# Block attention with q and k as seven block products, scores of one head issued ahead of the values of the next

### What is the reference?

```python
def _moba_forward(hidden_states, Wq, Wk, Wv, Wo):
    q = (hidden_states @ Wq).reshape(B, S, H, D)
    k = (hidden_states @ Wk).reshape(B, S, H, D)
    v = (hidden_states @ Wv).reshape(B, S, H, D)
    ...
    qk = jnp.einsum('bshd,bthd->bhst', q, k) * sm_scale
    ...
    qk = jnp.where(causal, qk, -INF)
    p = jax.nn.softmax(qk, axis=-1)
    o = jnp.einsum('bhst,bthd->bshd', p, v).reshape(B, S, H * D)
    return o @ Wo
...
h = _L0_tok_ref(x, L0_tok_Wq, L0_tok_Wk)
h = h + _L0_attn_ref(_layernorm(h, axis=-1), ...)
h = h + _L0_ffn_ref(_layernorm(h, axis=-1), L0_ffn_w1, L0_ffn_b1, L0_ffn_w2, L0_ffn_b2)
h = h + _L1_attn_ref(_layernorm(h, axis=-1), L1_attn_Wq, L1_attn_Wk, L1_attn_Wv, L1_attn_Wo)
h = h + _L1_ffn_ref(_layernorm(h, axis=-1), L1_ffn_lut, L1_ffn_gate_idx, L1_ffn_up_idx, L1_ffn_down_idx)
```

### Which lines change?

q and k were each a product of a 512-row weight block with 512 tokens. Now the two sequences of a chunk and the two halves of the 512 input features make 2 x 2 blocks, and (q, k) come from seven block products in place of eight, each of two 128-row pieces by 256 tokens. GpSimd forms the four sums of weight blocks (`T1` to `T4`) for two heads at a time, and four sums of tokens (`sum_pool`, once for each chunk, in the feed-forward and the first rounds). VectorE adds the products up in `quad_u2`, `quad_u3`, `quad_u4`, `quad_k` and `quad_q`. The values are made two heads wide in each round, the output is made for two heads at a time, two tiles a round. The scores of a head are issued before the values of the next; the probabilities times values come in the round after. Weights are loaded and split in eight groups in place of four.

```diff
-        def mo_q(pe, p, s, j, which, between=None):
...
-            pe_project(u, which, k_ps if which else q_ps,
-                       lambda i, kt: halves(slot, which)[i][:, kt * CH + j * P:kt * CH + j * P + P],
-                       lambda i, kt: tokT[i][:, kt, c * CH:c * CH + CH], between)
...
-        def mo_pe(pe, p, s, j, nround, nstep, rcond, scond):
-            if (rcond) is not False:
-                mo_q(pe, *nround, 0)
-            if s > 0 or j > 0:
-                mo_pv(pe, *last_of(p, s, j))
...
-                mo_q(pe, *nround, 1)
-                if (scond) is not False:
-                    mo_v(pe, *nstep, j)
...
-                mo_out(pe, p, s, j, weight_slot("moba", ((s - 1) % 8) // 4))
-            if (rcond) is not False:
-                pe.wait_ge(prob_lo, p * 32 + 4 * s + j + 1)
-                pe_scores(pe, mo_u(*nround))
...
+        def sum_pool(pool, c, jj):
...
+            ge.tensor_tensor(sum32(0), xb[:, 0, :], xb[:, 1, :], ALU.add)
+            ge.tensor_tensor(sum32(2), xa[:, 0, :], xb[:, 0, :], ALU.subtract).then_inc(sum_pool_done, 1)
+            ge.tensor_tensor(sum32(1), sum32(0), xa[:, 0, :], ALU.subtract).then_inc(sum_pool_done, 1)
+            ge.tensor_tensor(sum32(3), xa[:, 1, :], sum32(1), ALU.subtract).then_inc(sum_pool_done, 1)
...
+        def mo_qk_pool(pool, g):
...
+            ge.tensor_tensor(q0, k0, q0, ALU.subtract)
+            ge.tensor_tensor(k0, k1, k0, ALU.subtract).then_inc(mo_w, 1)
+            ge.tensor_tensor(k1, k1, q0, ALU.subtract).then_inc(mo_w, 1)
+            ge.tensor_tensor(q1, q1, k1, ALU.subtract).then_inc(mo_w, 1)
...
+        def mo_prod(n, x, bank, tokens):
+            s, j = n // 2, n % 2
             g, c = s // 4, s % 4
+            for kt in range(2):
+                for z, (i, y) in enumerate(PASSES):
+                    mm = te.matmul(ps[:, bank, 0:S], mo_set(g, x, i)[:, kt * 2 * P + j * P:kt * 2 * P + j * P + P], tokens(c, y, kt),
+                                   start=(kt == 0 and z == 0), stop=(kt == 1 and z == 2))
+            return mm
...
+        def mo_pe_first(pe, n):
+            if n % 8 == 0:
+                pe.wait_ge(mo_w, qk_ready(n // 8))
+            if n < 8 and n % 2 == 0:
+                c = n // 2
+                pe.wait_ge(sum_in, 64 * c + 64)
+                if c == 3:
+                    pe.wait_ge(ln_done, pe_tiles(48))
+                else:
+                    pe.wait_ge(ln_in, turned(2, c))
+            if n > 0:
+                pe.wait_ge(combined, 5 * n)
+            mo_prod(n, B11, 0, mo_raw(0, 0)).then_inc(prod_ps, 1)
+            mo_prod(n, T1, 3, mo_sum(0)).then_inc(prod_ps, 1)
...
+        def mo_pe_p6(pe, n):
+            mo_prod(n, T2, 1, mo_sum(1)).then_inc(prod_ps, 1)
...
+        def mo_pe_p7(pe, n):
+            mo_prod(n, T3, 2, mo_sum(2)).then_inc(prod_ps, 1)
...
+        def mo_pe_p2(pe, n):
+            pe.wait_ge(p1_copied, n + 1)
+            mo_prod(n, B21, 0, mo_raw(0, 1))
...
+        def mo_pe_p3(pe, n):
+            pe.wait_ge(combined, 5 * n + 1)
+            mo_prod(n, B22, 1, mo_sum(3)).then_inc(k_ps, 1)
...
+        def mo_pe_p4(pe, n):
+            pe.wait_ge(combined, 5 * n + 2)
+            mo_prod(n, T4, 2, mo_raw(1, 1)).then_inc(q_ps, 1)
...
+        def mo_v(pe, n, t):
...
             for kt in range(KT):
                 for z, (x, y) in enumerate(PASSES):
+                    mm = te.matmul(ps[:, mo_v_bank(n), t * S:t * S + S], tokT[x][:, kt, tt * P:tt * P + P], mo_wv(g, y)[:, kt * S:kt * S + S],
                                    start=(kt == 0 and z == 0), stop=(kt == KT - 1 and z == 2))
+            if t == 1:
+                mm.then_inc(mv_ps, 1)
...
+        def mo_out(pe, i):
+            s, tt = i // 4, i % 4
+            g = s // 4
+            if i % 16 == 0:
+                pe.wait_ge(mo_w, wo_ready(g))
+            pe.wait_ge(mo_lo, 2 * s + 2)
+            if i % 2 == 0:
+                pe.wait_ge(mv_lo, min(i // 2 + 5, MO_ROUNDS))
             else:
+                pe.wait_ge(mo_lo, min(i // 2 + 3, mo_outs_lo(i)))
+            if i >= 2:
+                pe.wait_ge(mw_acc, 8 + i - 1)
+            pairs = [(oH[s % 2][j][x][:, tt * P:tt * P + P], mo_wo(g, y)[:, j * D:j * D + D]) for j in range(2) for x, y in PASSES]
+            for z, (x, y) in enumerate(pairs):
+                mm = te.matmul(ps[:, mo_out_bank(i), :], x, y, start=(z == 0), stop=(z == len(pairs) - 1))
+            mm.then_inc(mw_ps, 1)
...
+        def mo_pe(pe, n):
+            new = n < MO_ROUNDS - 1
+            if new:
+                mo_pe_first(pe, n + 1)
+            if n == 0:
+                pe.wait_ge(ff_acc, TPC * (NC - 1) + 2)
+                pe.wait_ge(mv_lo, 1)
+            else:
+                pe.wait_ge(prob_lo, n)
+            pe_scores(pe, MU + n)
+            if new:
+                mo_v(pe, n + 1, 0)
+                mo_v(pe, n + 1, 1)
+                mo_pe_p6(pe, n + 1)
+                mo_pe_p7(pe, n + 1)
+                mo_pe_p2(pe, n + 1)
+            if n > 0:
+                mo_pv(pe, n - 1)
+            if new:
+                mo_pe_p3(pe, n + 1)
+                mo_pe_p4(pe, n + 1)
+            if n in (1, 2):
+                pe.wait_ge(mv_lo, n + 2)
+                ln_pe(pe, 2, NC - 1, 2 * n - 2)
+                pe.wait_ge(mo_lo, n)
+                ln_pe(pe, 2, NC - 1, 2 * n - 1)
+            if n >= 3:
+                mo_out(pe, 2 * (n - 3))
+                mo_out(pe, 2 * (n - 3) + 1)
...
+        def mo_act(act, n):
+            new = n < MO_ROUNDS - 1
+            if new:
+                act_p1(act, n + 1)
+            act_exp_row(act, MU + n, 0)
+            if new:
+                mo_act_v(act, n + 1)
+            act_exp_row(act, MU + n, 1)
+            if n > 0:
+                mo_act_o(act, n - 1)
+            if new:
+                mo_act_k(act, n + 1)
...
+        def quad_u2(dve, n):
+            dve.wait_ge(prod_ps, 4 * n + 3)
+            dve.wait_ge(p1_copied, n + 1)
+            if n > 0:
+                dve.wait_ge(combined, 5 * n - 2)
+            ve.tensor_tensor(part[:, 0, :], ps[:, 1, 0:S], part[:, 1, :], ALU.add).then_inc(combined, 1)
...
+        def quad_u3(dve, n):
+            dve.wait_ge(prod_ps, 4 * n + 4)
+            dve.wait_ge(combined, 5 * n + 1)
+            if n > 0:
+                dve.wait_ge(q_split, MU + n)
+            ve.tensor_tensor(part[:, 2, :], ps[:, 2, 0:S], part[:, 0, :], ALU.add).then_inc(combined, 1)
...
+        def quad_u4(dve, n):
+            dve.wait_ge(combined, 5 * n + 2)
+            if n > 0:
+                dve.wait_ge(k_split, MU + n)
+            ve.tensor_tensor(k_sum.rearrange("p (b t) -> p b t", b=2), part[:, 0:3:2, :],
+                             ps[:, 3, 0:S].rearrange("p (b t) -> p b t", b=1).to_broadcast([P, 2, S]), ALU.add).then_inc(combined, 1)
...
+        def quad_k(dve, n):
+            dve.wait_ge(k_ps, MU + n + 1)
+            dve.wait_ge(combined, 5 * n + 3)
+            ve.tensor_tensor(k_sum[:, 0:S], ps[:, 1, 0:S], k_sum[:, 0:S], ALU.add).then_inc(combined, 1)
...
+        def quad_q(dve, n):
+            dve.wait_ge(q_ps, MU + n + 1)
+            ve.tensor_tensor(part[:, 1:3, :], ps[:, 0:3:2, 0:S], part[:, 1:3, :], ALU.add).then_inc(combined, 1)
...
+        def mo_dve(dve, n, chain):
+            if n == MO_ROUNDS - 2:
+                ln_chunk(dve, ln_dve_x, 3, 0)
+            dve_max(dve, MU + n)
+            if n == MO_ROUNDS - 1:
+                mo_dve_last(dve, n, chain)
+                return
+            mo_dve_v(dve, n + 1)
+            dve_norm16_first(dve, n)
+            quad_u2(dve, n + 1)
+            quad_u3(dve, n + 1)
+            quad_u4(dve, n + 1)
+            dve_norm16_low(dve, n)
+            quad_k(dve, n + 1)
+            if n > 0:
+                mo_dve_o(dve, n - 1)
+            quad_q(dve, n + 1)
+            mo_dve_k(dve, n + 1)
+            mo_dve_q(dve, n + 1)
+            if n >= 3:
+                mo_dve_acc(dve, 2 * (n - 3))
+                mo_dve_acc(dve, 2 * (n - 3) + 1)
...
```

More of the change, by code:

```diff
@@ L181, in build @@
         p1_hi = sem("p1_hi")
-        p1T_in = [sem(f"p1T_in{c}") for c in range(NC)]
-        pr_in = [sem(f"pr_in{c}") for c in range(NC)]
+        turned_in = [sem(f"turned_in{c}") for c in range(NC)]
         pt_ps, pt_hi, pt_lo = (sem(x) for x in (
@@ L242, in build, with qk_ready, wv_ready, wo_ready @@
             "h_ps", "g32", "g_hi", "g_lo", "ff_out", "ff_bank", "ff_acc"))
+        prod_ps, p1_copied, combined = (sem(x) for x in (
+            "prod_ps", "p1_copied", "combined"))
+        sum_pool_done, sum_hi, sum_in = (sem(x) for x in (
+            "sum_pool_done", "sum_hi", "sum_in"))
+        mqk_in, mvo_in, mo_w, gl_in = (sem(x) for x in (
+            "mqk_in", "mvo_in", "mo_w", "gl_in"))
+        def qk_ready(g):
+            return 11 * g + 7
+        def wv_ready(g):
+            return 11 * g + 9
+        def wo_ready(g):
+            return 11 * g + 11
```

(172 more changed lines are left out.)

527 lines of the change are left out of this document (284 added, 243 removed).

### What does the profiler show before the change?

How to read it: one execution, slowest core, us unless ns; L and a number is a source line. 1 busy time by engine, 2 the same in 40 slices (tenths; PEclk the granted TensorE clock), 3 DMA queues, 4 the chain that set the end, 5 groups by cost and what they waited for, 6 DMA issues and landing times.

```text
span 2272.3 us, 31138 instructions
## 1 busy us (share of the span) xinstructions
PE 2201.6 (97%) x11802; PEld 1109.8 (49%) x11802; DVE 1616.0 (71%) x3649; ACT 698.4 (31%) x1626; POOL 408.5 (18%) x450
## 2 busy tenths in 40 slices
PE   7889999999999998999999999999999999999999
PEld 5665434444444443444455555555555555444444
DVE  5776899999989887577765555555555577588832
ACT  4554342242221112444343333333333333211111
POOL 5612440000001311541050003101200300410000
PEclk9999999999999999999999999999999999999999
DMA  7623555444314350321231112211311232100001
GB/s 219 166 62 95 184 190 183 150 170 165 126 51 148 125 183 32 87 65 33 68 104 35 35 29 72 68 33 35 103 36 32 69 68 52 61 1 1 1 1 74
DMA packets 209078, 193.83 MB, mean 85 GB/s; under 512 B 156576, under 2 KB 169376, under 8 KB 202784
## 3 DMA queue, kind: packets, MB, share of 16 engines
q1 hardware_dynamic: 206336, 184.50, 28.0%
q0 software_dynamic: 2304, 6.29, 1.0%
q10 hardware_dynamic: 288, 1.05, 0.1%
HBM read 126.80 MB, written 28.84 MB: 68 GB/s over the span
## 4 chain that ended last, share of the span: by engine, by line
PE 75%; DVE 16%; issue 5%; ACT 2%; POOL 1%; DMA 1%; DVEq 0%; SPq 0%; ACTq 0%; POOLq 0%
PE ps L283 13%; PE ps L844 12%; PE ps L1492 10%; PE ps L1295 7%; PE ps L1308 6%; PE ps L703 5%; PE ps L1124 4%; PE ps L856 4%; PE ps L1141 4%; DVE work L1008 2%; PE ps L1333 2%; DVE work L1026 2%; PE ps L297 2%; DVE work L928 1%; DVE work L923 1%
## 5 line engine op out<-in xcount | busy, mean ns | idle before, releaser
L844 PE MATMUL ps<-planes 128*128 128x512 f16 x1224 | 272.1, 381 | 8.6 <-DVE work L916 5.6
L844 PE MATMUL ps<-planes,wa 128*128 128x512 f16 x1080 | 239.5, 381 | 2.2 <-ACT work L882 2.2
L844 PEld LDWEIGHTS ps<-planes 128*128 128x128 f16 x1224 | 119.7, 98 | 152.1 <-DVE work L916 7.5
L893 ACT ACTIVATE work<-work 128x512 f16<-128x512 f32 x64 | 40.3, 630 | 451.1 <-DVE work L932 451.1
L283 PE MATMUL ps<-planes 128*128 128x512 f16 x768 | 177.1, 381 | 0.0
L283 PE MATMUL ps<-planes,wa 128*128 128x512 f16 x768 | 176.2, 379 | 0.0
L844 PEld LDWEIGHTS ps<-planes,wa 128*128 128x128 f16 x1080 | 105.8, 98 | 129.9 <-ACT work L882 2.7
L343 ACT ACTIVATE ps<-ps,nmax 128x128 f32<-128x128 f32 x160 | 54.5, 341 | 305.5 <-DVE nmax L336 305.5
L1008 DVE TENSOR_SCALAR work<-work,lutx,par 128x256 int32<-128x256 int32 x384 | 137.0, 430 | 0.0
L637 POOL TENSOR_TENSOR rstd<-rstd,half 128x4 f32<-128x4 f32 x16 | 17.8, 1115 | 653.8 <-DVE rstd L632 653.6
L1026 DVE COPY_PREDICATED work<-work 128x1024 f32<-128x1024 int16 x144 | 120.0, 833 | 21.3 <-DVE work L1026 0.5
(11 more groups left out here) (225 smaller groups left out, 4237.7 us busy)
## 6 DMA issues: line engine op xcount, KB each, us to landing
planes<-rw SPq DMA_DIRECT2D x13, 2048.0 KB, 8.2
wa<-rw SPq DMA_DIRECT2D x11, 2048.0 KB, 8.8
stg<-in_mo_w SPq DMA_DIRECT2D x16, 1024.0 KB, 5.6
planes<-in_rw_w SPq DMA_DIRECT2D x32, 256.0 KB, 3.5
rw<-planes SPq DMA_DIRECT2D x4, 2048.0 KB, 8.6
planes<-in_ff_w SPq DMA_DIRECT2D x32, 256.0 KB, 3.9
stg<-in_ff_w SPq DMA_DIRECT2D x8, 1024.0 KB, 5.3
work<-in_glu_idx SPq DMA_DIRECT2D x48, 128.0 KB, 2.1
```

The lines of the kernel that those rows point to most:

```text
L844: mm = te.matmul(ps[:, what, :], rw_w(q, what, i, kt, m), mix[what][j][:, kt, at:at + CH], start=(kt == 0 and z == 0), stop=(kt == KT - 1 ...
```

### How fast was the old version?

| | |
|---|---|
| median time | 2271.56 us (2271.41 to 2272.55) |
| profiled execution, span | 2272.3 us |
| TensorE matmul busy | 2201.6 us (97%) |
| VectorE busy | 1616.0 us (71%) |
| ScalarE busy | 698.4 us (31%) |
| GpSimd busy | 408.5 us (18%) |
| 1230 to 1280 us, inside the block attention | PE 50.00, DVE 28.63, ACT 15.86, granted clock 1.00 |
| 1130 to 1180 us, the feed-forward's end | PE 46.81 of 50 us |
| 1880 to 1930 us, the block attention's end | PE 48.04 of 50 us |

### Did it help?

The edit cost 3.3% of the run time.

The changed kernel takes 2347.11 us (2344.76 to 2348.49, 4 runs) beside 2272.06 us for the kernel before on the same chip: a ratio of 1.0332 (1.032 to 1.0344), 75 us slower.

A forecast was written before the change was run, and what follows sets the result against it. VectorE's order was taken to bound the block attention rounds: 0.7 us lost in about 60 rounds, 42 us, with the other stages unchanged, put the kernel at 2313 us, range 2280 to 2338.

The forecast's parts named there:

- the mechanism of the rounds: Block attention: TensorE, never idle before, now waits for VectorE inside each round; 0.7 us lost a round.
- TensorE's own work: Block attention round: seven products take 4.6 us in place of 5.2; pure TensorE work 11.8 us, worth 35 us in all.
- The ring: Block attention, scores to next scores: VectorE's order closes a chain longer than TensorE's work, 13.0 us, 13.1 with restart.
- TensorE's two waits: Inside a round: 0.5 us for the first sum, 0.8 us ahead of the second output block.
- the forecast's 42: Block attention: 0.7 us lost in each of about 60 rounds, 42 us in all.
- The strongest way to the other side: VectorE and ScalarE over 1 us sooner, both waits vanish, 11.8 us a round, 2236 us; chance of faster 0.14.
- the stages on either side I leave as they are: Stages before and after the block attention: taken as unchanged, with no loss or gain counted.
- The low halves: VectorE's chain in a round: 1.3 us after the sums, 0.7 us for the earlier head's result, with no GpSimd surcharge.

### Why was the prediction wrong?

The forecast was 2313 us, slower by 41; measured were 2347.11, slower by 75. The direction and the mechanism of the rounds held, the size did not.

- **The main cause of the slowdown is VectorE's additions inside the round.** q and k as seven products spare TensorE work, but five additions come onto VectorE, and TensorE must wait for them inside the round. With the additions cut to 8 columns and every wait kept, the kernel took 2267.74 us, 79 less, and a round 11.90 us in place of 13.05. So the additions' time is what the rounds lose by, shown by a run.
- **TensorE's own work, forecast as 11.8 us a round against 12.3.** Measured 11.90 against 12.34.
- **The ring, forecast as 13.0 to 13.1 us a round.** It is the chain of work from the scores of one round to those of the next, which must close before a new round can: scores, maxima, exponentials with the value copy in between, normalising, sums, low halves, the earlier head's result, second output block, next products, scores. Measured 13.05, with TensorE's two waits where they were placed, ahead of the product that needs the first sum and ahead of the second output block. Together they cost 1.15 us where 1.3 was forecast; that the total still came out is in part luck, as TensorE's own work was 0.1 us above its forecast. Moving the low half of the earlier result three operations up VectorE's queue took the round to 12.40 us and the kernel to 2324.99. 58 rounds above 12.34 are 41 us; the forecast's 42 was right for this term.
- **The strongest way to the other side, an unbroken TensorE at 2236 us,** did not come. Even with the additions all but gone the kernel was at 2267.74, since a round kept 11.90 us and the stages on either side still lost (5 us ahead of the first scores, 12 behind the scores of round 62, less 2 in the first rounds).
- **The step that failed: "the stages on either side I leave as they are".** They lost 23 us (the profiled executions, 75 us apart): 7 ahead of the first scores, 1 in the first rounds, 15 at the end. Another 3.4 us went where the block attention runs out: the last two rounds ahead of that end took 11.54 and 9.77 us before, and the full ring after. At the end the layer norm of the next stage goes through VectorE in whole chunks, ahead of what TensorE waits for: 12.3 us of waits and 4.2 us of lower granted clock behind them. Another order of the last two rounds took 5 us off the kernel (6 in that stretch of the profile). Ahead of the first scores GpSimd's new weight sums, in the middle of its splitting of weights, held up its small step of a layer norm; VectorE stood 9.2 us for it and TensorE's stretch grew from 248.0 to 253.6 us. With those sums cut short it was 249.8.
- **The low halves, forecast at one price in every round, are dearer beside GpSimd.** Those of k and q read two SBUF operands since the change; in one round of eight, beside GpSimd's weight sums, that of k took 1.2 to 1.6 us and that of q 1.75, in place of 0.68 each. With the sums cut short these rounds were as short as the others, 6 us less in the rounds, and the kernel took 2335.87 us, 11 less, the gain ahead of the first scores among it. By the Trainium skill, "SBUF — State Buffer", section "Who interferes with whom", a VectorE instruction with two SBUF inputs contends with a GpSimd instruction that reads SBUF. The traces agree: the low half of q took 0.69 us alone and 1.75 beside such an instruction.
- **The sum closes:** the forecast of 2313, 23 for the stages on either side, 3.4 where the rounds run out and 7 for the rounds above 13.05 make 2346.
- **Still open:** 1.2 us at the start of the feed-forward (that point lies between 880.2 and 884.2 us in the profiles of kernels that are alike up to there), and part of the 15 us at the end, which one order did not free.
- **The new order of scores and values was no part of the loss.** With the values put back ahead of the scores the kernel took 2506.51 us (one run). The value copy that now stands between the exponentials is a part of the ring: the reciprocal comes 2.72 us after their start, not 1.82. What the kernel would take with it elsewhere was not tried.

### What carries over to other kernels?

Fewer products trade matmul time for additions on the engine that evicts them: write down that engine's queue as a ring from the scores to the next scores, and compare its length, not its busy share (78% here), with the matmul time. Then go through both ends of the stage in the same way, since work that a full TensorE used to hide comes out there: here that was 23 of the 75 us. An operation whose PSUM operand becomes a second SBUF operand must be looked at together with what GpSimd does at that moment.

### What did the runs show of the hardware?

A VectorE operation of 512 columns with two SBUF operands took 0.68 us alone and up to 1.75 us beside a GpSimd operation that reads SBUF; GpSimd's own grew from 1.27 to 1.59 us. Three VectorE operations of the same size with one operand in PSUM (two of the additions and the low half of a head's result) stayed between 0.68 and 0.69 us in all 64 rounds, 15 or 16 of which ran beside GpSimd's work. In a chain of such collisions the operations ended in turn: VectorE's 0.55 us after GpSimd's, GpSimd's 1.12 us after VectorE's, VectorE's 0.55 us after that. What a collision costs the kernel depends on VectorE's slack: in the change as made a round got up to 1.2 us longer, in the kernel with short additions at most 0.6 us, and most collisions there cost nothing.
